# The first and the last attention step of a paged attention and LoRA block: other order of loads, tables and splits

## The edit

Loads: one array `first_at` takes the place of `page_at` and `pos_at`; `seq_i` is issued ahead of `iota`, and `iota` and what follows it are issued after the third piece of the first weights has landed. Tables: the norm weights are scaled once in place (one count of `tab_done`), a table is then two operations and not four, and each row's table is made in mid-step, one step before its use. Rotation: VectorE rotates the q of row 1 alone, without GpSimd. ScalarE: `x_high(1, 1)` and `boot_out_high(0)` stand behind the copies of q and k. TensorE: fewer matmuls of `keep_awake` before step 0, and eight of them within it. In `final_step`: another order of `low_rows`, `b1_rows` and v on ScalarE and VectorE, and of `a1_split(1)` and v on GpSimd.

```diff
-WARM = 12, 11, 4
+WARM = 9, 10, 4
...
             for j, (lo, hi) in enumerate(BOOT_COLS):
                 sp.dma_start(boot_raw[:, lo:hi], t["w_boot"][:, lo:hi]).then_inc(s_boot[j], 16)
             sp.dma_start(wnorm[:].rearrange("p k d -> p (k d)"), t["wnorm"]).then_inc(s_const, 16)
+            sp.dma_start(seq_i[:], t["seqlens"].partition_broadcast(P)).then_inc(s_seq, 16)
+            sp.wait_ge(s_boot[2], 16)
             sp.dma_start(iota[:], t["iota"]).then_inc(s_seq, 16)
-            sp.dma_start(seq_i[:], t["seqlens"].partition_broadcast(P)).then_inc(s_seq, 16)
             load_x(1, 1)
             sp.dma_start(out_raw.rearrange("p a n -> p (a n)"), t["w_boot"][:, WWO:GW]).then_inc(s_boot[len(BOOT_COLS)], 16)
             _, lengths = nc.values_load_multi_w_load_instructions(
...
 
             def step(n, par, x=True, w=True):
                 k_norm(n + 1)
-                q_rotate(n + 1)
+                if n:
+                    q_rotate(n + 1)
                 q_norm(n + 1, 1 - par)
                 if n == 0:
                     boot_out_low(1)
...
 
             a1_split(0)
+            a1_split(1)
             v_low(NT - 1, 1)
-            a1_split(1)
             pool.wait_ge(ra_hi, 1)
...
-            act.dma_start(page_at[:].rearrange("p k b c -> p (k b c)"), t["page_at"]).then_inc(s_page, 16)
-            act.dma_start(pos_at[:], t["pos_at"]).then_inc(s_page, 16)
+            act.dma_start(first_at[:], t["first_at"]).then_inc(s_page, 16)
             act.dma_start(ident[:], t["ident"]).then_inc(s_const, 16)
             act.wait_ge(added, 1)
             act.activation(spare[:, 0:1], spare[:, 2:3], ACT.Copy)
...
             for j in range(len(BOOT_COLS)):
                 boot_high(j)
             copy_kv(0, 0)
-            x_high(1, 1)
             copy_q(0)
             square_q(0)
             make_mask(0)
-            boot_out_high(0)
             qt_high(0)
             kt_high_of_row0(0)
             kt_high_of_row0(1)
+            x_high(1, 1)
+            boot_out_high(0)
             steps(step)
 
             def to_high(dst, src, done, count, hi_sem, scale=1.0):
...
                 x1t_high(0)
-                v_high(n, par)
+                low_high(0)
                 exponent(n, par, 2)
                 o_high(n - 1)
-                low_high(0)
                 pt_high(n, 0)
+                v_high(n, par)
                 to_high(ra_pair[:, 0], ra_raw[:], s_small, 16 * 6, ra_hi)
                 pt_high(n, 1)
                 exponent(n, par, 3)
...
                 dve.wait_ge(q_copied, n + 1)
                 if n < B:
-                    dve.wait_ge(tab_done, n + 1)
+                    dve.wait_ge(tab_done, n + 2)
                 if not (isinstance(n, int) and n == 0):
                     dve.wait_ge(qt_done, n)
                 dve.tensor_tensor(q_cos[:], q_sb[:], tabs[:, ds(n % B), 0, :].broadcast_to([P, REP, D]),
                                   ALU.mult).then_inc(q_mcos, 1)
 
+            def q_rotate(n):
+
+                q_times_cos(n)
+                dve.tensor_tensor(q_sin[:], q_sb[:], tabs[:, n:n + 1, 1, :].broadcast_to([P, REP, D]),
+                                  ALU.mult).then_inc(q_msin, 1)
+                dve.wait_ge(q_mcos, n + 1)
+                dve.wait_ge(q_msin, n + 1)
+                h = D // 2
+                dve.tensor_tensor(q_cos[:, :, 0:h], q_cos[:, :, 0:h], q_sin[:, :, h:D], ALU.subtract)
+                dve.tensor_tensor(q_cos[:, :, h:D], q_cos[:, :, h:D], q_sin[:, :, 0:h], ALU.add).then_inc(q_rot, 1)
+
...
                 if b == 0:
-                    dve.wait_ge(s_const, 32)
                     dve.wait_ge(s_trig0, 16)
+                    dve.wait_ge(tab_done, 1)
                 elif b == 1:
                     dve.wait_ge(s_trig1, 16)
                 elif b == 2:
                     dve.wait_ge(s_trig, 16 * (B - 2))
                 h = D // 2
                 for k in range(2):
-                    scale = -1.0 if k == 0 else float(D) ** 0.5
-                    for j in range(2):
-                        last = dve.scalar_tensor_tensor(
-                            out=tabs[:, b, 2 * k + j, :].rearrange("p (a d) -> p a d", a=2),
-                            in0=trig[:, b, j * h:(j + 1) * h].unsqueeze(1).broadcast_to([P, 2, h]), scalar=scale,
-                            in1=wnorm[:, k, :].rearrange("p (a d) -> p a d", a=2), op0=ALU.mult, op1=ALU.mult)
+                    last = dve.tensor_tensor(
+                        tabs[:, b, 2 * k:2 * k + 2, :].rearrange("p j (a d) -> p j a d", a=2),
+                        trig[:, b, :].rearrange("p (j d) -> p j d", j=2).unsqueeze(2).broadcast_to([P, 2, 2, h]),
+                        wnorm[:, k, :].rearrange("p (a d) -> p a d", a=2).unsqueeze(1).broadcast_to([P, 2, 2, h]), ALU.mult)
                 last.then_inc(tab_done, 1)
 
             def boot_low(j):
...
             dve.tensor_tensor(x_pair[0][:, 1], x0, x_pair[0][:, 0].bitcast(F32), ALU.subtract).then_inc(x_lo, 1)
             for j in range(len(BOOT_COLS)):
                 boot_low(j)
+            dve.wait_ge(s_const, 32)
+            dve.tensor_scalar(wnorm[:, 0], wnorm[:, 0], -1.0, None, ALU.mult)
+            dve.tensor_scalar(wnorm[:, 1], wnorm[:, 1], float(D) ** 0.5, None, ALU.mult).then_inc(tab_done, 1)
             dve.wait_ge(s_seq, 32)
             dve.tensor_scalar(seq_f[:], seq_i[:], -FAR, FAR, ALU.mult, ALU.add).then_inc(seq_done, 1)
             make_tabs(0)
-            q_times_cos(0)
-            dve.tensor_tensor(q_sin[:], q_sb[:], tabs[:, 0:1, 1, :].broadcast_to([P, REP, D]), ALU.mult).then_inc(q_msin, 1)
-            dve.wait_ge(q_mcos, 1)
-            dve.wait_ge(q_msin, 1)
-            h = D // 2
-            dve.tensor_tensor(q_cos[:, :, 0:h], q_cos[:, :, 0:h], q_sin[:, :, h:D], ALU.subtract)
-            dve.tensor_tensor(q_cos[:, :, h:D], q_cos[:, :, h:D], q_sin[:, :, 0:h], ALU.add).then_inc(q_rot, 1)
+            q_rotate(0)
             k_rope(0, 0)
             qt_low(0)
             kt_low_of_row0(0)
...
                 if first:
                     mask_min(n, par, 2)
-                    make_tabs(1)
+                if n + 1 < B:
+                    make_tabs(n + 1)
                 if w:
                     w_high(n + PIECES, par)
                 if not first:
                     mask_min(n, par, 2)
                 else:
                     normalise(n, 2)
-                q_times_cos(n + 1)
+                if first:
+                    q_rotate(n + 1)
+                else:
+                    q_times_cos(n + 1)
                 if first:
                     pt_low(n, 0)
...
                 if not first:
                     add_attention(n - 1)
-                if n + 2 < B:
-                    make_tabs(n + 2)
 
...
                 mask_min(n, par, 2)
+                lora1_low(0)
+                normalise(n, 2)
+                o_low(n - 1)
+                pt_low(n, 0)
                 dve.wait_ge(b1_hi, 1)
                 rows = slice(R1, 2 * R1)
                 dve.tensor_tensor(b1_rows[rows], b1_raw[rows], b1_rows[rows].bitcast(F32), ALU.subtract).then_inc(b1_lo, 1)
-                normalise(n, 2)
-                o_low(n - 1)
-                lora1_low(0)
-                pt_low(n, 0)
                 mask_min(n, par, 3)
                 pt_low(n, 1)
                 normalise(n, 3)
...
+            def keep_awake(bank, count):
+
+                for _ in range(count):
+                    pe.matmul(banks[:, bank, :], mask[:, 0, CACHE:KEYS], mask[:, 0:REP, CACHE:KEYS], start=True, stop=True)
+
...
                     values(n - 1, 1 - par)
                 transpose_p(n, 0)
                 scores(n, 3)
+                if first:
+                    pe.wait_ge(kv_copied, 2)
+                    keep_awake(7, 4)
                 transpose_q(n + 1)
                 if n + 1 < BY_ROWS:
                     transpose_cached_k(n + 1, 1 - par)
...
                     project_out(n - 1, 0, 2)
                 transpose_p(n, 1)
+                if first:
+                    keep_awake(7, 4)
                 if not first:
                     project_out(n - 1, 2, 10)
...
-            keep_awake(WARM[0])
+            keep_awake(4, WARM[0])
             project_kv(0, 0)
             project_q(0, 0)
-            keep_awake(WARM[1])
+            keep_awake(4, WARM[1])
             pe.wait_ge(s_const, 32)
             transpose_q(0)
             transpose_cached_k(0, 0)
             transpose_new_k(0, 0)
-            keep_awake(WARM[2])
+            keep_awake(4, WARM[2])
```

More of the change, by code:

```diff
@@ L141, in build @@
         wnorm = sb("wnorm", [P, 2, D], where=att)
-        page_at = sb("page_at", [P, 2, 2, KC - 1], I32, where=att)
-        pos_at = sb("pos_at", [P, 2], I32, where=att)
+        first_at = sb("first_at", [P, 4 * (KC - 1) + 2], I32, where=att)
+        page_at = first_at[:, 0:4 * (KC - 1)].rearrange("p (k b c) -> p k b c", k=2, b=2)
+        pos_at = first_at[:, 4 * (KC - 1):]
```

(21 more changed lines are left out.)

## The program it belongs to

```python
def _L0_cond_ref(x, Wq, Wk, Wv, Wo, q_norm_w, k_norm_w, k_cache, v_cache, block_table, cache_seqlens):
    ...
    q = jnp.einsum('bsd,ed->bse', x, Wq).reshape(bsz, seqlen, HQ, D)   # 32 heads of 128
    k = jnp.einsum('bsd,ed->bse', x, Wk).reshape(bsz, seqlen, HK, D)   # 8 heads
    v = jnp.einsum('bsd,ed->bse', x, Wv).reshape(bsz, seqlen, HK, D)
    q = _rmsnorm(q, q_norm_w)
    k = _rmsnorm(k, k_norm_w)
    pos = cache_seqlens[:, None] + jnp.arange(seqlen)[None, :]
    q = _rope(q, pos)
    k = _rope(k, pos)
    kc = k_cache[block_table].reshape(bsz, L, HK, D)                   # L = 512
    vc = v_cache[block_table].reshape(bsz, L, HK, D)
    k_all = jnp.concatenate([kc, k], axis=1)
    v_all = jnp.concatenate([vc, v], axis=1)
    ...
    scores = jnp.einsum('bqhd,bkhd->bhqk', q, k_all) * SCALE
    scores = jnp.where(valid[:, None, None, :], scores, -1e+30)
    probs = jax.nn.softmax(scores, axis=-1)
    o = jnp.einsum('bhqk,bkhd->bqhd', probs, v_all)
    return jnp.einsum('bse,de->bsd', o.reshape(bsz, seqlen, HQ * D), Wo)
x = x + _L0_cond_ref(...)
x = x + _L1_cond_ref(...)   # x W^T + (x A^T) B^T / 2, A chosen by row
x = x + _L2_cond_ref(...)   # linear layer with gated LoRA experts
x = x + _L3_cond_ref(...)   # gated feed-forward with LoRA
```

## Baseline

| | us |
|---|---|
| median of 3 runs | 1414.79 (1413.38 to 1415.3) |
| profiled execution, its own time | 1415.05 |
| span of the profile | 1413.3 |
| TensorE (PE) busy | 1393.9, 99% of the span |
| VectorE (DVE) busy | 1098.4, 78% |
| ScalarE (ACT) busy | 852.1, 60% |
| GpSimd (POOL) busy | 806.6, 57% |

### One profiled run, no edit

How to read it: one execution, slowest core, us unless ns; L and a number is a source line. 1 busy time by engine, 2 the same in 40 slices (tenths; PEclk the granted TensorE clock), 3 DMA queues, 4 the chain that set the end, 5 groups by cost and what they waited for, 6 DMA issues and landing times.

```text
span 1413.3 us, 26959 instructions
## 1 busy us (share of the span) xinstructions
PE 1393.9 (99%) x8031; PEld 1207.2 (85%) x8031; DVE 1098.4 (78%) x2231; ACT 852.1 (60%) x2092; POOL 806.6 (57%) x802
## 2 busy tenths in 40 slices
PE   7999999999999999999999999999999999999999
PEld 5888888888888888888888888888888788888887
DVE  6888888888888888888888888888888566555543
ACT  6666666666666676666667676667667323433332
POOL 7655555555555666666666666666566331444442
PEclk9999999999999999999999999999999999999999
DMA  5533333333333232322222222232332450343341
GB/s 182 162 103 106 108 115 96 110 102 102 101 106 105 70 78 69 71 65 65 66 66 66 65 75 72 64 72 46 94 81 76 131 109 23 99 135 115 113 123 68
DMA packets 191584, 129.87 MB, mean 92 GB/s; under 512 B 118976, under 2 KB 158528, under 8 KB 189008
## 3 DMA queue, kind: packets, MB, share of 16 engines
q1 hardware_dynamic: 190592, 126.97, 32.5%
q0 software_dynamic: 416, 1.11, 0.2%
q10 hardware_dynamic: 432, 0.07, 0.0%
HBM read 125.25 MB, written 24.64 MB: 106 GB/s over the span
## 4 chain that ended last, share of the span: by engine, by line
PE 79%; SPq 14%; issue 3%; DMA 1%; DVE 1%; POOL 1%; ACT 0%; ACTq 0%; DVEq 0%; POOLq 0%
PE banks L327 19%; PE banks L328 19%; PE banks L329 19%; PE banks L1444 10%; PE banks L1418 8%; SPq L347 7%; SPq L340 3%; SPq L400 3%; PE banks L1380 2%; PE banks L1670 1%; PE banks L1684 1%; PE banks L1497 1%; PE banks L1623 1%; SPq L374 1%; DMA trig<-in_trig,trig_at 1%
## 5 line engine op out<-in xcount | busy, mean ns | idle before, releaser
L747 ACT ACTIVATE prob<-prob,nbias 128x640 f32<-128x640 f32 x256 | 210.3, 822 | 156.4 <-DVE nbias L1019 156.4
L990 DVE TENSOR_TENSOR pt_pair<-banks,pt_pair 128x640 fp32r<-128x640 f32 x256 | 211.0, 824 | 108.1 <-ACT pt_pair L743 105.8
L1019 DVE CUSTOM_DVE_ANT_0 prob<-banks,mask,q_rs 128x640 f32<-128x640 f32 x256 | 220.2, 879 | 37.1 <-PE banks L329 37.1
L1444 PE MATMUL banks<-w_pair,o_pair 128*128 128x512 f32 x768 | 224.4, 414 | 0.0
L743 ACT ACTIVATE pt_pair<-banks 128x640 fp32r<-128x640 f32 x256 | 179.1, 700 | 46.6 <-PE banks L1418 46.5
L1418 PE MATMUL banks<-ident,prob 128*128 128x128 f32 x1280 | 184.9, 275 | 4.3 <-DVE pt_pair L990 4.2
L1418 PEld LDWEIGHTS banks<-ident,prob 128*128 128x128 f32 x1280 | 146.6, 140 | 47.5 <-issue 36.2
L327 PE MATMUL banks<-w_pair,x_pair 128*128 128x256 f32 (+1 forms) x512 | 178.4, 348 | 0.8 <-DVE acc L1044 0.8
L328 PE MATMUL banks<-w_pair,x_pair 128*128 128x256 f32 (+1 forms) x512 | 173.2, 338 | 0.0
L329 PE MATMUL banks<-w_pair,x_pair 128*128 128x256 f32 (+1 forms) x512 | 172.7, 337 | 0.0
L327 PE MATMUL banks<-kt_pair,qt_pair 128*128 128x320 f32 x512 | 164.1, 321 | 0.9 <-DVE kt_pair L990 0.9
(11 more groups left out here) (194 smaller groups left out, 3446.3 us busy)
## 6 DMA issues: line engine op xcount, KB each, us to landing
w_raw<-in_w_att SPq DMA_DIRECT2D x56, 320.0 KB, 3.2
w_raw<-in_fw SPq DMA_DIRECT2D x66, 256.0 KB, 3.4
x_raw<-in_xT SPq DMA_DIRECT2D x64, 256.0 KB, 3.2
kt_all<-in_kT SPq DMA_DIRECT2D x128, 128.0 KB, 2.5
kv_raw<-in_kv SPq DMA_DIRECT2D x384, 32.0 KB, 1.6
kt_raw<-kt_all SPq DMA_DIRECT2D x38, 256.0 KB, 3.0
kv_raw<-in_kv SPq DMA_DIRECT2D x608, 16.0 KB, 1.5
fb_all<-in_gu_b SPq DMA_DIRECT2D x32, 176.0 KB
```

Source lines behind the costliest of these rows:

```text
L747: act.activation(prob[:, h, :], prob[:, h, :], ACT.Exp, bias=nbias[:, h:h + 1], scale=-1.0, accum_out=psum_row[:, h:h + 1]).then_inc(exped, 1)
L990: dve.tensor_tensor(pair[1], src, pair[0].bitcast(F32), ALU.subtract).then_inc(lo_sem, 1)
L1019: dve.tensor_tensor_reduce(out=prob[:, h, :].rearrange("p (a n) -> p a n", a=2), in0=score_ps[h % 2][:, :, 0:HALF], in1=mask[:, n % B, :]. ...
L1444: last = pe.matmul(misc_ps, o_pair[:, j, h, :], w_pair[:, k, ds(at + h * HID, HID)], start=i == 0, stop=i == 3 * REP - 1)
```

## Forecast, written ahead of the run

TensorE, busy in 99% of the span, was taken to set the time; savings of 1.0 (before step 0), 1.5 (steps 0 to 2) and 4.0 us (last step) sum to 6.5, giving 1408.3 us, range 1404.5 to 1411.8.

## On the chip

The kernel needs nearly the same time, 0.4% less.

The changed kernel takes 1409.25 us (median of 5 runs, 1408.14 to 1409.7) against 1414.79: a ratio of 0.996 with a 95% interval of 0.995 to 0.9971, some 5.5 us faster. The profiled execution is the quickest of the five, 1408.14 us with a span of 1406.3, so the two traces lie 7.0 us apart and not 5.5.

A forecast was written before the change was run, and what follows sets the result against it.

The forecast's parts named there:

- the last step: Last attention step: new order removes block 1's 2.44 us wait for low_rows and slow matmuls behind it; 4.0 us saved.
- the early part: Before step 0 and in steps 0 to 2: 1.0 us and 1.5 us saved.
- The rotation of row 1's q: Step 0: VectorE rotates q 1.2 us sooner than GpSimd, but the new k's rope then ends last; nothing counted.
- GpSimd's subtractions under the rope of k: Early steps: GpSimd, free sooner, subtracts while VectorE ropes k, which waits it out; may take back 1 to 3 us.
- The filler matmuls: Early steps: a clock of 0.83 over 10 us cost about 1.7 us, which added filler matmuls may win.
- The tables: Early steps: row 2's rope tables, 4.09 us instead of 0.90 beside GpSimd, leave the path, with a later wait.
- The first loads: Before step 0: reordered loads and one index load make row 0's rope tables ready with q; 1.0 us saved.
- The way to slower: Rope of k held up 3 us and six steps waiting 0.9 us each for q: 1417 us; slower, chance 0.03.

## Afterwards

### Why the prediction was right, and where a step of it failed

**The time.** 1408.3 us was forecast, with 1404.5 to 1411.8; it took 1409.25. The gain is 5.5 us and not 6.5. The terms behind it came out unevenly: the last step as forecast, the early part (2.5 us forecast, 2.7 in the traces at step 13) from terms of which hardly one came out as forecast. That its sum is near is luck.

**The last step, 4.0 us forecast: right, and the main cause.** With the order of the last attention step put back alone, the kernel took 1413.16 us, so this part holds 3.9 of the 5.5 us. The reasons held as well. In the trace the first matmul of the second block no longer waits its 2.44 us for low_rows (the split result of the first LoRA product), the normalisation next to GpSimd's split of v takes 0.55 us and not 1.78, and the matmuls behind it run at 0.39 us and not 0.63. From the last step's start to the end the traces differ by 4.3 us, of which 1.6 are clock (granted 0.74 from 1101 to 1106 us before): a profile with the old order, but at full clock there, was 2.7 us longer than the changed kernel's over this stretch. All six profiles with the new order agree on it within 0.1 us (316.95 to 317.05), and the two with the old order took 319.6 and 321.2.

**The rotation of row 1's q, nothing forecast: the step that failed.** I looked at TensorE's wait for q, saw that the rope of the new k would end last in its place, and counted nothing. As far as TensorE's waits go that was so: 2.67 us became 0.58, and 3.75 for the new k stood behind it. But with the rotation put back on GpSimd alone the kernel took 1412.23 us, 3.0 more (2.5 by the ratios). What I left out is SyncE. Its page loads wait for GpSimd's split of row 0's v, and the residual's load is issued behind them. Freed from the rotation, GpSimd ended the split at 30.51 us and not at 34.05, and the residual's load went out at 43.40 and not 46.95. With the rotation put back, TensorE reached the projection of row 3's k and v early, waited 3.04 us for the residual's addition, and was granted a clock of 0.62 and 0.70 in the two stretches of 5 us from 55 to 65 us. By step 5, counted from the first scores, this profile was 2.8 us behind the changed kernel's. How firm the 3.0 us are is open: with GpSimd held behind the rope of k instead, TensorE waited 3.22 us for the same addition and was 2.5 us behind at step 5, but was level by step 13, since its steps did not wait for loads there and the changed kernel's did. The profile before had given the sign: SyncE's queue holds 14% of its whole chain of waits, and VectorE's addition of step 0's output waited for the residual's load, and TensorE 0.75 us for the addition. The first line is of its page, the second of its timeline:

```profile
PE 79%; SPq 14%; issue 3%; DMA 1%; DVE 1%; POOL 1%; ACT 0%; ACTq 0%; DVEq 0%; POOLq 0%
```

```profile
57.15 0.69 DVE L1044 TENSOR_TENSOR acc<-banks,acc 128x512 f32<-128x512 f32 x1 [1.08 <-DMA acc<-in_x]
```

**GpSimd's subtractions under the rope of k, 1 to 3 us forecast against the change: the mechanism was right, the path was not.** The rope took 3.4 us and not 1.0. Yet with GpSimd made to wait until the rope was done, the wait for k fell from 3.7 to 1.4 us, and the kernel took 1409.88 us, no faster than the changed kernel and by its ratio 2.3 us slower: the split of v came later, and TensorE waited 3.22 us for the residual instead. A wait on the busiest engine was taken for time lost by the change, while a load issued by a queue beside it came next.

**The filler matmuls, up to 1.7 us of clock forecast: not there.** From 30 to 40 us the granted clock was 0.66 and before 0.83. In the five profiles with a wait of 3.7 to 4.1 us for the new k it was 0.66 or 0.83; with the rotation on GpSimd or with the rope let through, the fillers in place, it was 1.00 in that stretch. So the rope's wait stood against this term. What the fillers are worth by themselves is open, as they were not taken out alone.

**The tables: too small at first, then given back.** I saw one late table of 4.09 us. In the trace the tables' old place also cost the steps 1 to 5 (a step counted from one addition to the residual to the next), of 17.5 to 17.69 us each against 17.21 to 17.22, which is another 2.2 us by step 5. With the tables back at the step's end, but still made in two operations and not four, these steps took 17.55 us, so by this profile 1.7 of the 2.2 are the place. But 1.6 us of the lead went again by step 13, where TensorE's steps take up to 17.72 us and the chain of waits runs through SyncE. In the profile with the tables back, the steps behind them had no wait for loads, and the kernel took 1410.17 us, which the runs cannot tell from 1409.25.

**The first loads, 1.0 us forecast: not shown.** The first scores came 1.33 us sooner in the profile of the change. But five other profiles with the same loads have them at 18.05 to 18.92 us, before they stood at 18.60, and with the old order put back alone at 18.36; that kernel took 1410.01 us, 0.8 more, inside the intervals.

**The way to slower.** Its first half came: the rope of k was held up, by 2.4 us. Its second did not: steps 1 to 5, with the tables in mid-step, took 17.21 us each, and TensorE waited for q in none of them.

The parts put back alone cost 3.9, 3.0, 0.9 and 0.8 us, more than the 5.5 that they give together, so they do not add up. That the early ones all end at the same queue would explain it; no run shows that it does.

### What to carry to other kernels

Read the chain of waits by stretch, not only over the whole span: where a queue that issues loads holds it, a wait on the busiest engine can be removed without any gain, and the operation that the queue waits for is the one to look at; moving it up by 0.9 us alone showed no clear gain here. When work moves from one engine to another, ask first what the freed engine will release, and then what it will collide with. A wait of 2.4 us on TensorE may cost more than itself: after it the granted clock was 0.74 over 5 us in one profile, and 1.00 after the same wait in another.

### What the runs showed that was not expected

SyncE's issue is a cost of its own: 16 loads of 32 KB each take 7.9 to 9.4 us to issue in the changed kernel, and reading one row's page numbers took 3.4 us at 225 us but 7.2 us at 45 us, just behind the issue of the residual's load, as the chain of waits after shows:

```profile
45.12 3.28 SPq L341
48.43 0.05 SPq L341
48.51 3.89 SPq L341
...
225.53 1.47 SPq L341
227.11 1.91 SPq L341
```

Whether that load is the reason was not tried. The start of the first scores varied by 1.65 us (17.27 to 18.92) over six profiles with the same first loads, so a single profile does not settle a microsecond there. With fewer filler matmuls before step 0, two of the seven profiles of changed kernels were granted a clock of 0.91 over the first 20 us, with first scores of 0.6 us in place of 0.38; the profile before was granted 1.00. Whether the fillers left out are the reason was not tried.
